# Sparse experts of a decoder block: row numbers and weights copied to a table, row buffers refilled once transposed

## The diff under test

POOL copies, for each list, the 128 x 5 token numbers of the row buffer to `slot_ids` and the 128 x 5 weights to `slot_weights`, and counts both on `meta_taken` (`keep_meta`). It does so for lists 0 to 2 ahead of the units, and for list l+3 between the sends of chunk 0 and those of chunk 1 of list l. VectorE's weighting and POOL's sends read the two tables. SP loads list l (from 3 on) when both chunks of list l-3 have been transposed and its numbers and weights have been copied. The eight loads of the first result part go from ahead of list 11 to ahead of list 13, behind a wait for the sends of unit 15. ScalarE runs a Silu on a tile of one column, whose result nobody reads, after its copies of the weights of expert 3 and ahead of the first copy of rows.

```diff
--- before.py
+++ after.py
@@ -259,6 +259,9 @@
         slot_f = sb("slot_f", [P, 6, TOPK])
         slot = sb("slot", [P, NB, TOPK], I32)
         xg = sb("xg", [P, 2, 2, CAPACITY], F16)
+        slot_ids = sb("slot_ids", [P, LISTS, LT], I32)
+        slot_weights = sb("slot_weights", [P, LISTS, LT])
+        idle = sb("idle", [P, 1])
 
         rows_in = w1[:, :, :, :, :].rearrange("p a i h e -> p (a i h e)").bitcast(F32)[:, 0:3 * LT * ROW].rearrange(
             "p (a j w) -> p a j w", a=3, w=ROW)
@@ -342,7 +345,7 @@
         chosen_ready = sem("chosen_ready"); ranks_in_bank = sem("ranks_in_bank"); ranks_taken = sem("ranks_taken")
         slots_ready = sem("slots_ready"); row_weights_ready = sem("row_weights_ready")
         rows_scattered = sem("rows_scattered"); rows_loaded = [sem(f"rows_loaded{i}") for i in range(3)]
-        xg_in_bank = sem("xg_in_bank"); xg_taken = sem("xg_taken")
+        xg_in_bank = sem("xg_in_bank"); xg_taken = sem("xg_taken"); meta_taken = sem("meta_taken")
         gate_up_in_bank = sem("gate_up_in_bank"); silu_ready = sem("silu_ready")
         hidden_ready = sem("hidden_ready"); hidden_high = sem("hidden_high"); hidden_split = sem("hidden_split")
         expert_output = sem("expert_output"); y_ready = sem("y_ready")
@@ -418,8 +421,10 @@
             sp.wait_ge(rows_scattered, 16 * NB * TOPK)
             for l in range(LISTS):
                 if l >= 3:
-                    wait_sent(2 * (l - 3) + 1)
-                if l == NE + 3:
+                    sp.wait_ge(xg_in_bank, 2 * (l - 3) + 2)
+                    sp.wait_ge(meta_taken, 2 * (l - 3) + 2)
+                if l == NE + 5:
+                    wait_sent(2 * NE - 1)
                     load_output(0)
                 own = slots[l * CAPACITY:(l + 1) * CAPACITY, :].rearrange("(p j) w -> p j w", p=P)
                 sp.dma_start(rows_in[:, l % 3, :, :], own).then_inc(rows_loaded[l % 3], 16)
@@ -594,14 +599,25 @@
             run_batches(pool, 0, NB + 6, cross_attention, range(UNITS))
 
             pool.wait_ge(y_zeroed, 16 * TOPK)
+            def keep_meta(l):
+
+                k = l // NE
+                pool.wait_ge(rows_loaded[l % 3], 16 * (l // 3 + 1))
+                nc.gpsimd.tensor_copy(slot_ids[:, l, :], rows_in[:, l % 3, :, ROW - 1 - k].bitcast(I32)).then_inc(meta_taken, 1)
+                nc.gpsimd.tensor_copy(slot_weights[:, l, :], rows_in[:, l % 3, :, k * (ROW - 1)]).then_inc(meta_taken, 1)
+
+            for l in range(3):
+                keep_meta(l)
             for n in range(UNITS_OF_ROWS):
                 l, c, e, k, first, tiles = unit_of(n)
+                pool.wait_ge(meta_taken, 2 * l + 2)
                 pool.wait_ge(y_ready, n + 1)
                 for j in range(tiles):
-                    row = rows_in[:, l % 3, first + j, :].bitcast(I32)
-                    nc.gpsimd.indirect_dma_start(y_part[k], bass.IndirectOffsetOnAxis(ap=row[:, ROW - 1 - k:ROW - k], axis=0),
+                    nc.gpsimd.indirect_dma_start(y_part[k], bass.IndirectOffsetOnAxis(ap=slot_ids[:, l, first + j:first + j + 1], axis=0),
                                                  y_sb[:, n % YB, j, :], None, bounds_check=TOKENS - 1,
                                                  oob_is_err=False).then_inc(y_sent[n % YB], 16)
+                if c == 0 and l + 3 < LISTS:
+                    keep_meta(l + 3)
 
 
         @block.scalar
@@ -733,6 +749,7 @@
                 take_weights(e, 1)
             take_weights(3, 0)
             take_weights(3, 1)
+            nc.scalar.activation(idle[:, :], neg_half[:, :], ACT.Silu)
 
 
             def take_rows(l):
@@ -1098,7 +1115,8 @@
                 dve.wait_ge(expert_output, n + 1)
                 if n >= YB:
                     dve.wait_ge(y_sent[n % YB], rows_sent(n - YB))
-                weight = rows_in[:, l % 3, first:first + tiles, k * (ROW - 1)]
+                dve.wait_ge(meta_taken, 2 * l + 2)
+                weight = slot_weights[:, l, first:first + tiles]
                 nc.vector.tensor_tensor(y_sb[:, n % YB, 0:tiles, :],
                                         ps[6 + c][:, 0:tiles * D].rearrange("p (j d) -> p j d", d=D),
                                         bcast(weight, D), ALU.mult).then_inc(y_ready, 1)
```

## The computation

```python
capacity = int(1.25 * T / E)
rank = jnp.cumsum(oh, axis=0) - 1
my_rank = jnp.sum(rank * oh, axis=-1)
keep = (my_rank < capacity).astype(w.dtype)
comb = jnp.einsum('tk,tke->te', w * keep, oh.astype(w.dtype))
for e in range(E):
    g = jax.nn.silu(xf @ gate_proj_w[e].T)
    u = xf @ up_proj_w[e].T
    y = g * u @ down_proj_w[e].T
    out = out + comb[:, e:e + 1] * y
```

## Where the time went without the edit

| | us |
|---|---|
| median of three runs | 1139.51 |
| lowest and highest of them | 1137.63, 1140.44 |
| the profiled execution | 1138.84 |
| its span | 1137.10 |
| busy in it: PE, DVE, ACT, POOL | 903.4, 761.8, 604.8, 519.5 |

### Profiler output for the unedited kernel

The page is one execution under the profiler, slowest core; times in us unless marked ns, Lnnn a source line. Parts: engine busy times, 40 slices in busy tenths (PEclk is TensorE's granted clock), DMA queues, the critical chain, the costliest instruction groups (busy, mean ns, idle before and its releaser), DMA issues.

```text
span 1137.1 us, 29575 instructions
## 1 busy us (share of the span) xinstructions
PE 903.4 (79%) x11543; PEld 710.5 (62%) x11543; DVE 761.8 (67%) x1899; ACT 604.8 (53%) x1390; POOL 519.5 (46%) x877
## 2 busy tenths in 40 slices
PE   5899999999999996988888888888884555552570
PEld 4688888888888785666666666666663444442450
DVE  4888878888788875677877877877766433332352
ACT  2666666666666664666656666666552432221230
POOL 4444444444445453245357465475556223332333
PEclk9999999999999999899999999999986767676775
DMA  9940000000000000000001000010400111113115
GB/s 205 173 132 2 2 2 2 2 2 2 2 2 2 2 1 11 11 16 11 12 20 35 11 28 23 18 33 17 127 21 31 46 39 41 44 39 104 40 45 166
DMA packets 54494, 43.28 MB, mean 38 GB/s; under 512 B 10004, under 2 KB 48203, under 8 KB 54357
## 3 DMA queue, kind: packets, MB, share of 16 engines
q1 hardware_dynamic: 49408, 32.94, 12.1%
q0 software_dynamic: 4608, 8.30, 2.3%
q10 hardware_dynamic: 340, 0.14, 0.1%
HBM read 21.46 MB, written 21.12 MB: 37 GB/s over the span
## 4 chain that ended last, share of the span: by engine, by line
DVE 44%; PE 27%; issue 13%; DMA 8%; POOL 4%; ACT 2%; SPq 1%; POOLq 0%; DVEq 0%; ACTq 0%
PE ps L1150 23%; DVE nmax L1012 9%; DVE nmax L775 6%; DVE rsum L782 5%; DMA w<-slots 4%; POOL y_part L602 4%; DVE zT L808 3%; DVE kT L825 3%; DMA y_part<-wo_all,w 3%; DVE raw_gu L820 2%; DVE kT L912 2%; DVE q_part L912 1%; DVE rinv L785 1%; PE ps L1473 1%; DVE xT L792 1%
## 5 line engine op out<-in xcount | busy, mean ns | idle before, releaser
L1012 DVE TENSOR_REDUCE nmax<-ps 128x2 f32<-128x512 f32 x256 | 163.8, 682 | 36.6 <-PE ps L1150 35.7
L708 ACT ACTIVATE probsT<-ps 128x512 f32<-128x512 f32 x256 | 139.5, 601 | 57.5 <-PE ps L1150 55.3
L602 POOL DMA_INDIRECT y_part<-wo_all,w x80 | 79.7, 996 | 157.2 <-DVE wo_all L1102 128.5
L635 ACT ACTIVATE probs<-ps,nmax 128x128 f32<-128x128 f32 x512 | 143.3, 383 | 10.7 <-DVE nmax L775 10.7
L1150 PE MATMUL ps<-probsT,va 128*32 128x128 f32 x2048 | 139.1, 278 | 5.2 <-ACT zT L713 5.2
L480 POOL TENSOR_TENSOR probs<-probs,rinv 128x512 f32<-128x512 f32 x128 | 133.1, 1040 | 17.8 <-DVE rinv L785 17.8
L629 ACT COPY probsT<-ps 128x512 f32<-128x512 f32 x128 | 75.2, 588 | 100.0 <-PE ps L1201 99.9
L1150 PEld LDWEIGHTS ps<-probsT,va 128*32 128x32 f32 x2048 | 104.8, 111 | 23.4 <-issue 16.2
L775 DVE TENSOR_REDUCE nmax<-ps 128x4 f32<-128x512 f32 x128 | 83.4, 673 | 38.8 <-PE ps L1150 38.8
L1150 PE MATMUL ps<-xT_hi,w 128*128 128x128 f16 x1024 | 98.7, 222 | 7.0 <-DVE raw_gu L820 5.0
L1473 PE MATMUL ps<-ident_h,w 128*128 128x128 f16 x160 | 19.4, 273 | 103.7 <-DMA w<-slots 102.7
(11 more groups left out here) (219 smaller groups left out, 2338.4 us busy)
## 6 DMA issues: line engine op xcount, KB each, us to landing
slots<-blank SPq DMA_DIRECT2D x1, 5200.0 KB, 43.2
w<-slots SPq DMA_DIRECT2D x16, 325.0 KB, 2.8
y_part<-blank SPq DMA_DIRECT2D x2, 2048.0 KB, 31.2
ctx_row<-in_ctx SPq DMA_DIRECT2D x32, 128.0 KB, 2.0
raw_gu<-y_part SPq DMA_DIRECT2D x16, 256.0 KB, 4.6
out_x<-x_all SPq DMA_DIRECT2D x8, 256.0 KB, 4.4
y_part<-wo_all,w POOLq DMA_INDIRECT x80, 2.2
slots<-rows,slot POOLq DMA_INDIRECT x64
```

The source lines that it names most:

```text
L602: nc.gpsimd.indirect_dma_start(y_part[k], bass.IndirectOffsetOnAxis(ap=row[:, ROW - 1 - k:ROW - k], axis=0), y_sb[:, n % YB, j, :], None, ...
L635: last = nc.scalar.activation(probs[:, u, i * P:(i + 1) * P], ps[u][:, i * P:(i + 1) * P], ACT.Exp, bias=nmax[:, u, i:i + 1])
L708: last = nc.scalar.activation(probsT[:, 2 * (t % 2) + a, :], ps[2 + a][:, :], ACT.Exp)
L1012: last = nc.vector.reduce_max(nmax2[:, b % 2, t:t + 2, l + a], ps[a][:, :].rearrange("p (t k) -> p t k", t=2), AX_X, negate=True)
```

## Timing with the edit

Run time went down by 9.3%.

The changed kernel takes 1033.13 us in the median of four runs (1031.73 to 1035.44), against 1139.75 us of before beside it. The ratio is 0.9075, with a 95% interval from 0.9059 to 0.9092. The prediction was 1034 us, in a range from 1026 to 1060. The profiled execution after has a span of 1031.3 us.

The account below looks back on a forecast made before the run. List loads waiting for landed sends bound the kernel, POOL's sends afterwards: 903.38 + 79 x 1.32 + 13 x 0.45 puts the last send at 1013.5 us, 105.4 earlier, so 1034 us; range 1026 to 1060.

Parts of the forecast that it names:

- The bound before: Lists before the change: SP's next list load waits for landed sends into y_part, 14.42 us per list.
- The sends: POOL's 80 sends in the lists: 1.02 us each plus a gap of 0.30 us, 1.32 us together.
- The stops: POOL's 13 stops for two copies between chunk 0 and chunk 1: 0.45 us each, ends 0.1 and 1.4 us.
- Rival 4: POOL refills itself between sends and copies: slower, possibly 1249 us, decided from 8.6 us per stop; chance 2%.
- The first send's preparation: POOL, first send of a list: 0.96 us of preparation, which leaves the path after the change.
- The start: POOL's first send at 903.38 us, from which the last send was counted.
- The compute loop: PE, ScalarE and VectorE: less than 6.36 us per list, against 6.60 us for POOL's five sends.
- The output loads: SP's eight loads ahead of list 13: PE stalls 8 to 9 us, with 5.5 us of cover on POOL.
- The output buffers: Five y buffers: 7.1 us of preparation, sends and landing over 2.5 lists, 2.8 us per list; no bound.
- Silu's table: ScalarE's table load of 1.28 us moves into idle time before the lists; gain 0.
- rival 1: TensorE stays at 1.2 GHz in the lists, 10.7 us per list, in all 1087 us; chance 7%.
- rival 2: VectorE's subtraction holds POOL up, 26 us less the 3 already in the pitch: 1057 us; chance 6%.

Follow-up runs that it names:

- e_gate: Changed kernel with SP again waiting for the sends of list l-3, copies behind chunk 1, output loads ahead of list 11: 1138.66 us, 1.0005 of before.
- e_out11: Changed kernel with the eight output loads ahead of list 11 instead of 13: 1040.15 us, 0.9142 of before.
- e_pe: Changed kernel with the row transposes of lists 3 to 15 done three times instead of once: 1026.94 us, 0.9021 of before.
- e_hlo: Changed kernel with VectorE's subtraction for the low half replaced by a one-operand copy, so the low half is wrong: 1027.07 us, 0.9016 of before.
- e_out12: Changed kernel with the eight output loads ahead of list 12 instead of 13: 1033.71 us, 0.9077 of before.

## Afterwards

### Why the prediction was right

The stretch that sets the end was worked out as 79 x 1.32 + 13 x 0.45 = 110.1 us and measured 111.8; the last send was put at 1013.5 and started at 1013.17. Term by term:

- **The bound before.** The wait of SP for landed sends, with the output loads in their old place, held all 105 us: with both back, the time is 1.0005 of before (e_gate). The place alone is worth 7.6 us of it (e_out11).
- **The sends.** 1.02 us was taken, 1.050 measured (84.0 us for 80), 2.4 us too little over the stretch. It was above the 1.037 of the scatters, my upper end, and above the 1.04 us that the prediction itself had named as a sign of being wrong. The sum came out all the same, because other terms made up for it (see the start, below). The gap of 0.30 us was right: 66 of them make 20.1 us.
- **The stops.** 0.45 us was taken. A plain one costs 0.18, as the two copies overlap (0.13 us apart) and the first begins as the send before it ends; three with a held copy cost 0.9 to 1.0 us. The 13 come to 4.7 us beyond plain gaps instead of 5.9. Rival 4 is out: nothing like 8.6 us.
- **The first send's preparation** was misread. The chain's 0.96 us of issue is not a price of the first send. It stands between the 0.32 us that the chain counts of that send and the start of the second, and 0.32 + 0.96 is the usual 1.28 us from one send to the next. The send had started before it:

```profile
976.97 0.98 POOL L602 DMA_INDIRECT y_part<-wo_all,w  x1 [8.36 <-DVE wo_all L1102]
```

  VectorE's products were ready at 976.21, so the first send paid 0.76 us. The sum does not use the 0.96. The 1.4 us at the upper end of a stop, the 7.1 us of the output buffers and the 4.5 us from landing to send (it was 4.2) do; a plain stop shows no such price.
- **The start.** The first send came at 901.39, 2.0 us earlier than before, since attention and the scatters ended that much earlier in this execution (list 0's load at 882.63 instead of 884.75). In the other profiles of these kernels it lies between 899.8 and 903.2 with no order to it. I had kept it at 903.38. This and the 1.2 us of the stops set off the 2.4 us of the sends; to that extent it was luck that 1034 was nearer than its terms. The tail behind the last send is 18.1 us in both traces, as taken.
- **The compute loop.** It was to be under 6.36 us per list and was 5.56. PE is not the bound (e_pe had 14 us more on it and was no slower).
- **The output loads.** Predicted: SP starts at 960.7, load 13 goes at 965.8, PE resumes at 970.9 after a stall of 8 to 9 us. Measured: 960.66, 966.44, 972.14 and 7.5 us; and POOL did not notice. VectorE had unit 22's products ready at 975.48 and POOL came to them at 980.61, so the cover was 5.1 us against 5.5. The cover is real: two places earlier it is gone and costs 9.8 us of stretch (e_out11).
- **The output buffers** were no bound of POOL, as said, but they were not idle either. Once VectorE was five units ahead, at 947 us, it waited for a landed send seven times, 12.3 us in all. The prediction had spread the cost of a buffer over 2.5 lists and seen no wait; a slower POOL behind five buffers holds back the engines before it.
- **Silu's table** brought nothing, as said.
- **TensorE at 1.2 GHz (rival 1)** did not come: 1.00 from 906 to 940 us. Behind the stall at list 13 the granted clock was 0.87 from 972 to 990 us, and PE had time for it.
- **VectorE holds POOL up (rival 2)** is the part of the mechanism that I underrated. It does, but only when POOL's operation begins second, which happened 19 times, not at each of the 32 subtractions. It cost some 6 us of sends (1050 against 977 ns) and 2.3 us of stops, not the 23 us of the rival. The Trainium skill (SBUF — State Buffer, "A bandwidth-pool intuition that's wrong (but worth ruling out)") has the mechanism right: POOL is blocked until VectorE's operation ends. Its example of a held DMA that takes five times as long is not this case: the longest send took 1.75 us, 0.98 being usual.

### What to carry to other kernels

When a ring of buffers is held by a few bytes that a late stage still needs, copy those bytes out and free the buffer at its last bulk reader; then ask at once which engine is next, and what each copy costs on that engine. Here it was POOL, and the copies belonged on ScalarE. Where a queue does other work between two loads, count the finished units that the slowest engine has in hand at that moment: that count, times its time per unit, is how long the loads may take.

### What the runs showed of the hardware

- A POOL operation that begins while VectorE runs its subtraction or addition of two SBUF operands, or a converting copy from SBUF to SBUF, does its work only after that operation ends: a send ended 0.84 us after it (935.50 in the trace after; 0.83 us with the one-operand copy of e_hlo), a 128x5 copy 0.04 us after it. Two sends that began only 0.01 and 0.04 us after a subtraction (e_out12, 980.76 and 993.16) were not held up; there the subtraction took 0.99 and 1.03 us instead of 0.96.
- If the send began first, it and the subtraction or addition both kept their length in the trace after. With the converting copy one of the two could become longer: in six cases the send, which ended 0.12 or 0.13 us after the copy, in two the copy (e_hlo).
- So POOL's time depends on the phase between the engines: 14 us more of matmuls made the kernel faster by 5.6 us in the medians (ratios 0.9021 and 0.9076, on two chips), and half of them made it no faster (0.9072 against 0.9066, on one).
- Behind a table load of 1.28 us the next activation began 0.01 us after its end.
- Two 128x5 copies on POOL start 0.13 us apart, and a stop with both costs 0.18 us where neither is held up.
- Beside the eight output loads, with the DMA engines busy for 91% of 960 to 972 us, a send took 5.1 us to land instead of 2.2 (962.24 in the trace after).
